# Roots, weight scaling and masking on GpSimd, the embedding in whole rows, and new orders, in an eight-core AdaLN, attention and FFN kernel

## What was changed

- The embedding weights and condition come in one load with two whole rows a partition, into a buffer of their own instead of two buffers that the in0 and in1 weights also use.
- The reciprocal roots of x and r are two GpSimd steps (add, then a power of -0.5) instead of eight on VectorE. The roots of q and k stay.
- The scaling of the weights (qka, in, up) is a pass of its own on GpSimd; high and low parts are then plain.
- Keys with queries, and values, are copied whole by ScalarE to SBUF, and GpSimd makes the four masked copies from there.
- Scores are two steps each instead of one, and the orders of all engines are new.

```diff
+        emb = kp[0][:, 0:KT * (2 * D + B)].rearrange("p (k n) -> p k n", k=KT)
...
+                "emb": (emb_in.rearrange("(p k) n -> p k n", k=KT), emb),
...
+        def root(eng, name, n, dst, src):
+            eng.tensor_scalar(src, src, EPS, None, ALU.add).then_inc(root_eps, 1)
+            eng.wait_ge(zeros, nth(POOL_ORDER, ZEROS, ("half", 0)))
+            eng.wait_ge(root_eps, NB * (name == "r_rms") + n + 1)
+            eng.tensor_tensor(dst, src, minus_half[:, :], ALU.pow).then_inc(done[name][n], 1)
...
+            elif name[:6] == "a_mask":
+                t = int(name[-1])
+                eng.wait_ge(copied, COPIES.index((f"a_copy{t}", n)) + 1)
+                eng.wait_ge(once["head_masks"], 1)
...
+                for h in range(4):
+                    ins = eng.tensor_scalar(k1p[n][:, t, :, :, h, :].rearrange("p m b s -> p (m b) s"),
+                                            qk[n][:, t, 2 * P:4 * P].rearrange("p (c s) -> p c s", s=S),
+                                            kmask[:, 4 + h:5 + h], None, ALU.mult)
...
+            elif name == "v_mask":
+                eng.wait_ge(copied, COPIES.index(("v_copy", n)) + 1)
+                eng.wait_ge(once["g_col"], 1)
+                for b in range(4):
+                    ins = eng.tensor_scalar(vx[n][:, :, :, b, 0:HD].rearrange("p t h d -> p (t h) d"),
+                                            xm[n][:, :, :].rearrange("p k (u d) -> p (k u) d", d=HD), blocks[:, b:b + 1],
+                                            None, ALU.mult)
...
+        def weigh_rows(eng, name):
+            eng.wait_ge(loaded[load_of(name)], 16)
...
+            for st, _, _, scale in split_parts(name):
+                ins = eng.tensor_scalar(st, st, scale, None, ALU.mult)
+            ins.then_inc(split[name], 1)
...
+            elif name[:6] == "a_copy":
+                after(eng, f"a_turn{t}", n)
+                scaled(eng, qk[n][:, t, :], A[n][:, t, :]).then_inc(copied, 1)
+            elif name == "v_copy":
+                after(eng, "a_v", n)
+                scaled(eng, xm[n][:, :, :].rearrange("p k n -> p (k n)"), X[n][:, :]).then_inc(copied, 1)
...
 POOL_ORDER = [
-    ("mt_zero", 0), ("warm_zero", 0), ("x_shift0", 1), ("x_shift1", 1), ("lo", "up0"), ("lo", "up1"), ("lo", "in0"),
...
+    ("warm_zero", 0), ("half", 0), ("mt_zero", 0), ("x_rms", 0), ("x_rms", 1), ("x_shift1", 1), ("x_shift0", 1),
+    ("weigh", "up0"), ("weigh", "in0"), ("lo", "up0"), ("a_mask0", 0), ("a_mask1", 0), ("weigh", "qka0"),
+    ("a_mask0", 1), ("a_mask1", 1), ("v_mask", 0), ("weigh", "qka1"), ("v_mask", 1), ("r_rms", 0), ("lo", "qka1"),
+    ("lo", "qka0"), ("r_rms", 1), ("weigh", "up1"), ("weigh", "in1"), ("lo", "up1"), ("b_weigh0", 0), ("b_weigh1", 0),
...
 SP_ORDER = [
-    ("load", "x0"), ("load", "emb_s"), ("load", "w_qk0"), ("load", "w_qk1"), ("load", "up1"), ("load", "w_v"), ("load", "qka"), ("load", "wout"), ("load", "wo_a"),
...
+    ("load", "emb"), ("load", "w_qk0"), ("load", "w_qk1"), ("load", "in1"), ("load", "in0"), ("load", "wo_a"),
+    ("load", "up0"), ("load", "wout"), ("load", "w_v"), ("load", "qka"), ("load", "up1"), ("load", "wv"),
```

More of the change, by code:

```diff
@@ L42, with nth @@
     CONSTS += _width
-LOADS = ["emb_s", "emb_t", "consts", "w_qk0", "w_qk1", "w_v", "wout", "wo_a", "wv", "qka",
+LOADS = ["emb", "consts", "w_qk0", "w_qk1", "w_v", "wout", "wo_a", "wv", "qka",
          "in0", "in1", "up0", "up1", "down0", "down1", "b0"]
+WEIGHED = ("qka0", "qka1", "in0", "in1", "up0", "up1")
 SPLITS = ["qka0", "qka1", "in0", "in1", "up0", "up1", "down0", "down1", "b0"]
-SCALED_FIRST = ("in0", "in1", "up0", "up1")
 WARM = 3
+ZEROS = ("warm_zero", "mt_zero", "half")
+def nth(order, kinds, step):
+    return [s for s in order if s[0] in kinds].index(step) + 1
 def load_of(split):
@@ L61 @@
 BLOCK_STEPS = [
-    "x_square", "x_rms", "x_norm", "x_turn", "x_scale", "x_shift",
-    "a_qk0", "a_qk1", "a_v", "a_v_out", "a_square0", "a_square1", "a_sum0", "a_sum1", "a_rms",
-    "a_scale0", "a_scale1", "a_turn0", "a_turn1", "a_heads0", "a_heads1", "a_scores",
+    "x_square", "x_rms", "x_norm", "x_turn", "x_scale", "x_shift0", "x_shift1",
[2 rows of a table added]
     "a_max0", "a_max1", "a_less0", "a_less1", "a_exp0", "a_exp1", "a_flip0", "a_flip1",
@@ L68 @@
     "b_q", "b_k", "b_v0", "b_v1", "b_q_out", "b_k_out", "b_v_out0", "b_v_out1",
-    "b_scores", "b_max0", "b_max1", "b_less0", "b_less1", "b_exp0", "b_exp1", "b_rowsum0", "b_rowsum1", "b_weigh0", "b_weigh1",
+    "b_scores0", "b_scores1", "b_max0", "b_max1", "b_less0", "b_less1", "b_exp0", "b_exp1", "b_rowsum0", "b_rowsum1", "b_weigh0", "b_weigh1",
     "b_flip0", "b_flip1", "b_pv", "m_tanh", "m_mul", "m_turn", "m_out",
 ]
-APART = ["x_norm", "x_scale", "x_shift", "a_v_out", "a_heads0", "a_heads1", "r_norm", "r_hi", "b_q_out", "b_k_out", "b_v_out0",
+APART = ["x_norm", "x_shift0", "x_shift1", "a_v_out", "a_heads0", "a_heads1", "r_norm", "r_hi", "b_q_out", "b_k_out", "b_v_out0",
@@ L76 @@
          "b_v_out1", "b_weigh0", "b_weigh1", "m_out"]
 SP_ORDER = [
-    ("load", "x0"), ("load", "emb_s"), ("load", "w_qk0"), ("load", "w_qk1"), ("load", "up1"), ("load", "w_v"), ("load", "qka"), ("load", "wout"), ("load", "wo_a"),
-    ("load", "up0"), ("load", "wv"), ("load", "in0"), ("load", "in1"), ("load", "b0"), ("load", "down0"),
-    ("load", "down1"), ("b_move", 0), ("b_move", 1), ("f_store1", 0), ("f_store0", 0), ("f_store0", 1),
-    ("f_store1", 1),
+    ("load", "emb"), ("load", "w_qk0"), ("load", "w_qk1"), ("load", "in1"), ("load", "in0"), ("load", "wo_a"),
@@ L84 @@
+    ("load", "up0"), ("load", "wout"), ("load", "w_v"), ("load", "qka"), ("load", "up1"), ("load", "wv"),
+    ("load", "b0"), ("load", "down0"), ("b_move", 0), ("load", "down1"), ("b_move", 1), ("f_store1", 0),
+    ("f_store0", 0), ("f_store0", 1), ("f_store1", 1),
 ]
 PE_ORDER = [
-    ("warm", 0), ("warm", 1), ("warm", 7), ("warm", 8), ("warm", 9), ("warm", 11), ("warm", 12), ("emb_shift", 0),
-    ("warm", 13), ("warm", 15), ("emb_scale", 0), ("x_turn", 0), ("warm", 19), ("a_qk0", 0), ("a_qk1", 0),
[3 rows of a table removed]
@@ L91 @@
-    ("r_turn", 0), ("b_v0", 0), ("b_k", 0), ("b_q", 0), ("b_v1", 0), ("r_turn", 1), ("b_scores", 0), ("b_k", 1),
[5 rows of a table removed]
+    ("warm", 0), ("warm", 1), ("warm", 7), ("warm", 8), ("warm", 9), ("warm", 11), ("warm", 12), ("warm", 13),
+    ("warm", 15), ("emb_scale", 0), ("emb_shift", 0), ("x_turn", 0), ("warm", 19), ("a_qk0", 0), ("x_turn", 1),
[3 rows of a table added]
+    ("a_less1", 1), ("a_pv1", 1), ("r_turn", 0), ("r_mm", 1), ("b_k", 0), ("b_v0", 0), ("b_q", 0), ("r_turn", 1),
[6 rows of a table added]
 ]
 ACT_ORDER = [
[9 rows of a table removed]
+    ("load", "x0"), ("load", "consts"), ("load", "x1"), ("x_square", 0), ("x_square", 1), ("a_square0", 0),
[9 rows of a table added]
@@ L108 @@
 ]
 DVE_ORDER = [
-    ("x_rms_0", 0), ("x_rms_1", 0), ("x_rms_2", 0), ("x_rms_3", 0), ("x_rms_4", 0), ("x_rms_5", 0), ("x_rms_6", 0),
-    ("shift_cols", 0), ("g_col", 0), ("x_rms_7", 0), ("cols", 0), ("x_norm0", 0), ("x_norm1", 0), ("scale_cols", 0),
[19 rows of a table removed]
+    ("masks", 0), ("cols", 0), ("x_norm0", 0), ("x_norm1", 0), ("scale_cols", 0), ("shift_cols", 0), ("x_scale0", 0),
[15 rows of a table added]
 ]
 POOL_ORDER = [
[4 rows of a table removed]
+    ("warm_zero", 0), ("half", 0), ("mt_zero", 0), ("x_rms", 0), ("x_rms", 1), ("x_shift1", 1), ("x_shift0", 1),
[5 rows of a table added]
@@ L137 @@
 ]
+COPIES = [step for step in ACT_ORDER if step[0][:6] in ("a_copy", "v_copy")]
 def bass_adaln_attention_ffn(nc, x, emb_in, consts_d, w_qkv, w_out, wo_a, wv, qka2, w_inT, w_upT, w_downT, b_rows, out):
@@ L168, in bass_adaln_attention_ffn @@
         small = sb("small", [P, 5])
+        minus_half = sb("minus_half", [P, TB])
         warm_in = sb("warm_in", [P, 256], BF16)
@@ L213, in bass_adaln_attention_ffn @@
         flat_th = th[:, :, :, :].rearrange("p k c n -> p (k c n)")
-        w_shift_cond = flat_th[:, 0:KT * (D + B)].rearrange("p (k n) -> p k n", k=KT)
-        w_emb = [flat_gu[:, 0:KT * D].rearrange("p (k n) -> p k n", k=KT), w_shift_cond[:, :, 0:D]]
-        condT = w_shift_cond[:, :, D:D + B]
+        emb = kp[0][:, 0:KT * (2 * D + B)].rearrange("p (k n) -> p k n", k=KT)
+        w_emb = [emb[:, :, 0:D], emb[:, :, D:2 * D]]
+        condT = emb[:, :, 2 * D:2 * D + B]
         wvn = vj[0][:, :, :, :].rearrange("p b t r -> p (b t r)").rearrange("p (k n) -> p k n", k=KT)
@@ L222, in bass_adaln_attention_ffn @@
         mblk = vs2[0][:, 0:2].rearrange("p k t (h r) -> p k (t h) r", r=R)
-        q1T = [qT[n][:, :].rearrange("p (t m n) -> p t m n", t=TB, m=KT) for n in range(NB)]
+        q1T = [qk[n][:, :, 0:2 * P].rearrange("p t (m n) -> p t m n", m=KT) if ("a_copy0", n) in COPIES else
+               qT[n][:, :].rearrange("p (t m n) -> p t m n", t=TB, m=KT) for n in range(NB)]
         q2T = [qT[n][:, :].rearrange("p (m t n) -> p m t n", t=TB, m=KT) for n in range(NB)]
```

(184 more changed lines are left out.)

## The computation

```python
# x (128, 32, 256), cond (128, 256); 16 heads of 16
scale, shift = split(cond @ W_emb + b_emb)
xn = rms_norm(x, g_norm) * (1 + scale) + shift
q, k, v = heads(xn @ W_qkv);  q, k = rms_norm(q, g_q), rms_norm(k, g_k)
o = softmax(q @ k.T / 4) @ v                      # first attention, not causal
hidden = o + o @ W_out
# FFN layer
h1 = rmsnorm(hidden, ln1_w); h = rmsnorm(hidden, ln2_w)
attn = causal_attention(h1, Wq, Wk, Wv) @ Wo.T
mod = 0.1 * tanh(attn @ A)
gate = silu(h @ W_in.T + mod * (h @ A) @ B)
return x + hidden + (gate * (h @ W_up.T)) @ W_down.T
```

## The kernel as it stood

| | |
|---|---|
| time, median of 3 | 104.54 us |
| profiled execution, slowest core (0), span | 103.1 us |
| spans of the eight cores | 98.4 to 103.1 us |
| busy: TensorE, VectorE, ScalarE, GpSimd | 92.2, 65.1, 48.6, 28.1 us |
| chain that ended last, by engine | PE 59%, DVE 22%, DMA 11%, issue 4% |
| granted clock of TensorE, mean of core 0 and die medians | 0.934; 0.974, 0.981 |

### One profiled run, no edit

The page is one execution under the profiler, slowest core; times in us unless marked ns, Lnnn a source line. Parts: engine busy times, 40 slices in busy tenths (PEclk is TensorE's granted clock), DMA queues, the critical chain, the costliest instruction groups (busy, mean ns, idle before and its releaser), DMA issues.

```text
span 103.1 us, 2624 instructions; the slowest of 8 cores (98.4 to 103.1 us)
## 1 busy us (share of the span) xinstructions
PE 92.2 (89%) x1046; PEld 75.7 (73%) x1046; DVE 65.1 (63%) x176; ACT 48.6 (47%) x104; POOL 28.1 (27%) x26
## 2 busy tenths in 40 slices
PE   4978999999796793949999999999999999999990
PEld 3767515639484563629969957999999999999990
DVE  0047557989899899939457679389866061452841
ACT  1330039989999959353596952455200343120000
POOL 3000000400049300000004750856981350540500
PEclk9996559999999999755899999999999999999999
DMA  1989999730000500940001210212000000011002
GB/s 10 201 228 290 318 305 340 246 152 2 0 6 3 159 0 8 260 146 0 0 36 72 62 40 6 102 50 58 0 0 6 3 0 6 0 45 56 0 0 102
DMA packets 6779, 8.56 MB, mean 83 GB/s; under 512 B 656, under 2 KB 5392, under 8 KB 6768
## 3 DMA queue, kind: packets, MB, share of 16 engines
q1 hardware_dynamic: 6080, 7.77, 24.6%
q10 hardware_dynamic: 688, 0.63, 2.5%
HBM read 7.35 MB, written 1.05 MB: 81 GB/s over the span
## 4 chain that ended last, share of the span: by engine, by line
PE 59%; DVE 22%; DMA 11%; issue 4%; ACT 1%; ACTq 1%; DVEq 0%
PE b_banks L521 14%; PE gate_up_banks L521 11%; DMA xa<-in_x 11%; PE down_bank L761 6%; PE x_bank L761 5%; PE a_banks L521 3%; DVE mx L847 2%; PE x_bank L514 2%; DVE ss L937 2%; PE a_banks L577 2%; PE down_bank L514 2%; DVE tok L955 2%; PE a_banks L508 2%; DVE nw L835 2%; DVE wqkv_lo L355 2%
## 5 line engine op out<-in xcount | busy, mean ns | idle before, releaser
L344 POOL TENSOR_TENSOR gl<-gu,gh 128x512 fp32r<-128x512 f32 x7 | 9.0, 1286 | 15.6 <-ACT gh L362 9.9
L353 POOL TENSOR_TENSOR win_lo<-th,win_hi 128x1024 fp32r<-128x1024 f32 x1 | 2.4, 2381 | 21.2 <-ACT win_hi L362 21.2
L353 POOL TENSOR_TENSOR wup_lo<-stage,wup_hi 128x1024 fp32r<-128x1024 f32 x2 | 4.8, 2394 | 10.2 <-ACT wup_hi L362 10.2
L546 PE MATMUL gate_up_banks<-warm_in 128*128 128x256 bf16 x30 | 5.9, 372 | 1.5 <-POOL warm_in L1014 1.5
L809 ACT ACTIVATE th<-b_banks 128x512 f32<-128x512 f32 x4 | 2.4, 600 | 8.3 <-PE b_banks L741 8.3
L362 ACT ACTIVATE kp<-a_banks,kmask 128x256 f32<-128x256 f32 (+1 forms) x12 | 5.9, 571 | 0.8 <-PE a_banks L521 0.8
L988 DVE SCALAR_TENSOR_TENSOR th<-th,gate_up_banks 128x512 f32<-128x512 f32 x4 | 2.7, 687 | 5.3 <-ACT th L809 5.3
L353 POOL TENSOR_TENSOR wdn_lo<-stage,wdn_hi 128x1024 fp32r<-128x1024 f32 x2 | 4.8, 2423 | 4.2 <-DVE wdn_hi L364 4.2
L546 PEld LDWEIGHTS gate_up_banks<-warm_in 128*128 128x128 bf16 x30 | 4.0, 137 | 2.7 <-POOL warm_in L1014 1.5
L577 PE MATMUL a_banks<-wqk,xm 128*128 128x512 f32 x8 | 5.8, 860 | 0.2 <-DVE xm L325 0.2
L325 POOL TENSOR_TENSOR xm<-xm,shiftT 128x256 f32<-128x256 f32 x2 | 1.2, 614 | 17.0 <-DVE xm L927 17.0
(11 more groups left out here) (242 smaller groups left out, 325.7 us busy)
## 6 DMA issues: line engine op xcount, KB each, us to landing
stage<-in_w_upT SPq DMA_DIRECT2D x2, 512.0 KB, 11.9
stage<-in_w_downT SPq DMA_DIRECT2D x2, 512.0 KB, 5.6
stage<-in_qka SPq DMA_DIRECT2D x1, 528.0 KB, 12.5
wqk<-in_w_qkv SPq DMA_DIRECT2D x2, 256.0 KB, 9.4
th<-in_w_inT SPq DMA_DIRECT2D x1, 512.0 KB, 12.4
gu<-in_w_inT SPq DMA_DIRECT2D x1, 512.0 KB, 11.5
kept<-vs SPq DMA_DIRECT2D x2, 256.0 KB, 2.6
vj<-kept SPq DMA_DIRECT2D x16, 32.0 KB, 1.8
```

The costliest lines, as they stand in the source:

```text
L344: eng.tensor_tensor(gl[:, c % 2], gu[:, c % 2], raw(gh[:, c % 2]), ALU.subtract).then_inc(f_lo[c % 2], 1)
L353: ins = eng.tensor_tensor(lo_ap, st, raw(hi_ap), ALU.subtract)
L546: pe.matmul(GUb[:, 0, 0:256], warm_in[:, 0:P], warm_in[:, :], start=True, stop=True)
```

## Timing with the edit

New time over old: 1.267, so slower.

The changed kernel takes 131.58 us (median of 4 runs, 130.97 to 132.81) where the kernel before takes 104.8 us beside it: a ratio of 1.267, 95% interval 1.253 to 1.282. It is slower by some 27 us on every core alike (the cores' spans are 125.0 to 130.1 us, where they were 98.4 to 103.1). In some executions of a kernel the cores of one die run at a lower granted clock and take some per cent longer; the medians here are over all executions and the ratios over the others, and both executions with plain copies and three of four with masks and scaling on ScalarE were of that kind.

The account below looks back on a forecast made before the run. The prediction took VectorE to bound the kernel up to about 46 us and TensorE behind that. 6.5 us off VectorE, less 2.5 for waits and 0.5 for new orders, gave 3.5: 104.5 becomes 101.0 us, range 98.6 to 104.0.

Parts of the forecast that it names:

- How much work VectorE would lose: First 46 us: x root, low parts of qka weights, head masking and residual root leave VectorE, some 6.5 us.
- The rate of GpSimd: GpSimd's masked copies, priced by a 1.04 us one-source 128x1024 pass: four key copies near 1.1 us, values near 2.2.
- The queue of GpSimd: GpSimd makes masked copies in order behind up0's low part, some 2.4 us; this can hold first scores near their place.
- Waits: Masked copies queued on GpSimd ahead of the first scores: about 2.5 us of the gain taken back.
- The strongest way to the other side: Scores and first projections wait for GpSimd's single queue; two 3 us waits give 105.8 us; slower by over 1%: 0.11.
- The new orders: Other new orders in the engines' lists: 0.5 us of the gain taken back.
- The roots and the loads: Second block's x root, 2.5 us on the chain, becomes two GpSimd steps of 0.6 to 1 us, saving 1.5.
- TensorE's late work stays the same: After about 46 us TensorE is nearly full and unchanged, so what the first 46 us lose comes off the end.

## Review

### Why the prediction was wrong

The forecast was 101.0 us, a gain; the kernel takes 131.6 us. The main cause is that GpSimd multiplies by a scalar of each partition at about three times the price of the plain pass that the forecast took for it, with 43.4 us of such work in one queue that the other engines wait for: with plain copies in its place the kernel took 110.15 us.

- **How much work VectorE would lose.** The forecast had some 6.5 us leave VectorE. Up to the point where the second norm's low part is made (the marker), VectorE's busy time fell from 31.75 to 28.82 us, so 2.9 us; with masks and scaling back on ScalarE, and the same VectorE steps, it was 26.4 us, so 5.3 us. The steps do leave, and part of the gain is lost again beside GpSimd's work. ScalarE's fell from 28.07 to 16.84 us. In the stretch from 28 to 44 us the fall looks far larger (VectorE 15.13 to 6.87 us), since both engines wait there. The relief was worth nothing, as another engine became the one that all others waited for.
- **The rate of GpSimd.** This step failed, and it is the main cause. The prediction priced GpSimd's masked copies by a plain pass in the trace before, 1.04 us for 128x1024. A multiply by a scalar of each partition takes 2.85 us for that size, 0.92 us for a 128x256 key copy and 1.58 us for a 128x512 value copy: 3.7 us for a tile's keys and 6.24 us for a block's values where 1.1 and 2.2 were forecast. With plain copies in the places of all masks and scalings (the factors are left out), and everything else as changed, the kernel took 110.15 us in place of 131.58: 21.4 of the 26.8 us. With the mask given as a second tensor (0.61 and 1.04 us a copy) it took 120.95 us. The Trainium skill ("GPSIMD Engine Reference", Engine selection) has one-input work on GpSimd at roughly line rate; the plain copy bears that out with 1.04 us for 1024 columns, the multiply by a partition's scalar does not. The Trainium skill ("GPSIMD Engine Reference", Elementwise — side-by-side cycle accounting) puts two-input work near 2.6 cycles an element, an estimated 2.2 us for 1024 columns at the 1.2 GHz of that section; the traces agree, with 2.35 us for a subtraction of 1024 columns.
- **The right rate would not have been enough.** With plain copies, close to the rate that was assumed, the kernel still took 110.15 us against 104.98 before: slower, and outside the range of 98.6 to 104.0. So the other terms below failed too, and by enough to turn the sign.
- **The queue of GpSimd.** Its work was looked at step by step and never summed. Masks of keys 14.7 us, of values 12.5 us and weight scaling 16.2 us are 43.4 us more; the scaling was not priced at all. Between 19.2 and 59.6 us there is scarcely a gap in GpSimd's row. Waits were put at 2.5 us, and ahead of the marker alone the kernel lost 20.1 us. The strongest way to the other side that was named, GpSimd's single queue, was the right mechanism, but with two waits of 3 us, and with 0.11 as the chance of a slower kernel. Its 105.8 us doesn't follow from its terms either: 3 and 3 us in place of the 2.5 taken off bring the sum of 101.0 to 104.5.
- **The new orders, put at 0.5 us.** Too little. With masks and scaling back on ScalarE the kernel took 115.06 us with the new lists and 104.33 us with the old ones, so with the masking on ScalarE the lists cost 10.7 us. In part that is TensorE's order: it made block 0's values at 23.73 us and not at 17.82, so ScalarE's 2.47 us of masked values, and the keys behind them, came late. What the lists cost beside GpSimd doing the work isn't separated; with plain copies there 5.2 us are left over the kernel before, and the later loads and the orders share them in parts that no run tells apart.
- **The roots and the loads.** The price of two GpSimd steps, 0.6 to 1 us, came from no row, and it held: the second block's root of x took 1.1 us in place of 2.5 us (the two steps 0.24 and 0.71 us). But the loads were put at nothing, and x now arrives later. The kernel squares it for block 1 at 13.1 to 15.3 us over the cores, where it was 10.0 to 13.1 (medians 13.7 and 11.8), which is at least as much as the root gives. With the old orders, masks and scaling on ScalarE, and the roots on GpSimd, the time was that of before (ratio 1.0004, 0.994 to 1.007).
- **TensorE's late work stays the same.** It didn't: the time from the marker to the end grew from 57.6 to 64.5 us on the slowest core, and from 56.1 to 61.5 by the medians of the cores. By these medians it was 58.4 with plain copies, and 56.7 with the old lists and all of masks and scaling on ScalarE, so some 3 of the 5.4 us go with the rate (two scaling passes of 2.85 and 3.32 us stand on the chain there), and the rest with the lists or loads. Ahead of the marker the granted clock was 0.75 and 0.60, while TensorE worked 6.66 us of 16 and 10.16 us of 17, against 0.96 from 28 to 44 us before. Its busy time up to the marker grew with that from 38.3 to 42.4 us for the same products. The low clock comes where TensorE waits, and adds to the loss.

### What to carry to other kernels

Sum what an idle engine is given, in its order, against the time at which others need its last step; a share of 27% busy says nothing of what 43 us more do, most of them at one place. Take the rate of exactly the form that will run there: on GpSimd a copy, a two-tensor subtraction and a multiply by a partition's scalar had 1.04, 2.35 and 2.85 us for the same 128x1024. The idle time that a new bottleneck makes is no work saved: add up an engine's busy time to the same step, before and after. And an order list is made for durations; when those change, undo the list along with them before judging what is left.

### What the runs showed of the hardware

Unexpected was that GpSimd is slower with a scalar of each partition than with the same scalar spread as a second tensor: 0.92 against 0.61 us for 128x256 and 1.58 against 1.04 us for 128x512.

VectorE also waited on GpSimd without any semaphore. This is one step of VectorE's timeline in the changed kernel, ahead of it GpSimd's two-tensor step that runs from 26.01 to 28.36 us:

```profile
26.69 1.72 DVE L873 TENSOR_SCALAR nw<-ss 128x64 f32<-128x64 f32 x1
```

The same step takes 0.20 us at its other place, and here it ends at 28.41, 0.05 us behind GpSimd's. With masks and scaling on ScalarE it took 0.77 us and ended at 27.43, 0.05 us behind a GpSimd step that ended at 27.38. The Trainium skill ("SBUF — State Buffer", SBUF: two separate sides) says that VectorE in some modes and GpSimd lock a shared port pair for a whole instruction; these two places agree, and at 1.5 and 0.6 us they are small beside 26.8.

There is more of it than these two. VectorE's list up to the marker is the same in three kernels and took 26.4 us with masks and scaling on ScalarE, 28.8 us in the changed kernel and 31.5 us with the mask as a second tensor. That all of the difference is the shared port isn't shown.
